# Expert results added onto the output in memory by the scatter, instead of stored, reloaded and added at the end

**Profiler page.** How to read it: one execution, slowest core, us unless ns; L and a number is a source line. 1 busy time by engine, 2 the same in 40 slices (tenths; PEclk the granted TensorE clock), 3 DMA queues, 4 the chain that set the end, 5 groups by cost and what they waited for, 6 DMA issues and landing times.

```text
span 676.8 us, 14140 instructions
## 1 busy us (share of the span) xinstructions
PE 616.0 (91%) x4031; PEld 544.6 (80%) x4032; DVE 513.7 (76%) x1703; ACT 391.4 (58%) x1127; POOL 262.6 (39%) x246
## 2 busy tenths in 40 slices
PE   3999999999989999996999999999997999999930
PEld 2788789888868988885888888888897999999930
DVE  5788788979868897884889798899678555656625
ACT  2577577756747775673676677676743444444410
POOL 4665332252163226124321621622445644444420
PEclk9999999999999999997999999999999999999985
DMA  9225000000010000000000000001113222222239
GB/s 263 64 64 150 23 1 1 10 25 0 2 33 0 0 8 24 0 3 24 13 1 1 32 1 1 29 5 32 33 44 96 75 63 63 56 59 66 59 115 282
DMA packets 42019, 30.91 MB, mean 46 GB/s; under 512 B 4992, under 2 KB 39392, under 8 KB 41952
## 3 DMA queue, kind: packets, MB, share of 16 engines
q1 hardware_dynamic: 37600, 21.16, 12.1%
q0 software_dynamic: 4352, 8.99, 3.9%
HBM read 17.93 MB, written 12.21 MB: 45 GB/s over the span
## 4 chain that ended last, share of the span: by engine, by line
PE 56%; issue 17%; DVE 10%; POOL 7%; DMA 3%; SPq 3%; ACT 3%; POOLq 0%; DVEq 0%
PE bank L499 9%; PE bank L503 9%; PE bank L500 9%; PE bank L575 6%; PE bank L751 6%; PE bank L589 5%; PE bank L594 4%; POOL qT L399 4%; PE bank L740 3%; DVE pr L1041 3%; POOL xs_dram L388 2%; SPq L363 2%; DVE pr L1028 1%; PE bank L725 1%; PE bank L556 1%
## 5 line engine op out<-in xcount | busy, mean ns | idle before, releaser
L399 POOL TENSOR_TENSOR qT<-qT_in,qT 128x512 fp32r<-128x512 f32 x64 | 84.8, 1326 | 216.7 <-ACT qT L830 215.1
L835 ACT ACTIVATE pr<-pr,nmax 128x128 f32<-128x128 f32 (+3 forms) x256 | 142.5, 559 | 39.0 <-DVE nmax L1028 36.9
L1028 DVE CUSTOM_DVE_ANT_0 pr<-bank,cst 128x128 f32<-128x128 f32 (+3 forms) x256 | 117.3, 489 | 48.2 <-PE bank L503 43.9
L843 ACT COPY pT<-bank 128x128 f32<-128x128 f32 (+3 forms) x256 | 105.4, 422 | 83.7 <-PE bank L575 81.2
L575 PE MATMUL bank<-cst,pr 128*128 128x128 f32 x640 | 104.6, 276 | 5.8 <-issue 5.5
L1041 DVE TENSOR_SCALAR pr<-pr,rinv 128x128 f32<-128x128 f32 (+3 forms) x256 | 102.2, 444 | 2.5 <-DVE rinv L1037 0.3
L474 POOL DMA_INDIRECT y_dram<-pr,wgu_in x72 | 69.1, 960 | 78.9 <-ACT pr L927 75.0
L589 PE MATMUL bank<-pT,vw 128*128 128x384 f32 (+2 forms) x384 | 95.1, 384 | 0.0
L575 PEld LDWEIGHTS bank<-cst,pr 128*128 128x128 f32 x640 | 79.1, 141 | 19.4 <-issue 8.9
L589 PEld LDWEIGHTS bank<-pT,vw 128*128 128x128 f32 x384 | 71.4, 190 | 24.3 <-issue 0.3
L499 PE MATMUL bank<-kT,qT 128*128 128x256 f32 (+2 forms) x192 | 81.5, 424 | 0.7 <-POOL qT L399 0.3
(11 more groups left out here) (152 smaller groups left out, 1229.5 us busy)
## 6 DMA issues: line engine op xcount, KB each, us to landing
wgu_in<-xs_dram SPq DMA_DIRECT2D x72, 65.0 KB, 1.9
x_all<-L_attn_x SPq DMA_DIRECT2D x8, 256.0 KB, 4.3
pT<-y_dram SPq DMA_DIRECT2D x8, 256.0 KB, 4.7
vw<-y_dram SPq DMA_DIRECT2D x8, 256.0 KB, 5.4
out<-x_all SPq DMA_DIRECT2D x8, 256.0 KB, 4.1
wgu_in<-L_ffn_Wg SPq DMA_DIRECT2D x9, 176.0 KB, 2.3
wgu_in<-L_ffn_Wu SPq DMA_DIRECT2D x9, 176.0 KB, 2.4
wd_sb<-L_ffn_Wd SPq DMA_DIRECT2D x2, 576.0 KB, 6.6
```

Source lines behind the costliest of these rows:

```text
L399: pool.tensor_tensor(qT[1][:, h % 2, :], qT_in[:, h % 2, :], qT[0][:, h % 2, :].bitcast(F32), ALU.subtract).then_inc(pool_ql, 1)
L835: act.activation(p, p, ACT.Exp, bias=nmax[:, h % 2, qt:qt + 1], scale=-1.0, accum_out=rsum[:, h % 2, qt:qt + 1]).then_inc(act_p, 1)
L843: act.copy(pT[:, h % 2, 0:qt + 1, qt * 128:(qt + 1) * 128], t_bank[qt % 2][:, 0:(qt + 1) * 128].rearrange("p (k q) -> p k q", q=128)).then ...
L1028: dve.tensor_tensor_reduce(out=pr[:, h % 2, PR[qt]:PR[qt + 1]], in0=s_bank[qt], in1=cst[:, C_MASK + T - w:C_MASK + T], scale=-SCALE, scala ...
```

**Starting point.**

| | before |
|---|---|
| measured time, median | 678.16 us |
| profiled execution, span | 676.8 us |
| TensorE (PE) busy | 616.0 us, 91% |
| VectorE (DVE) busy | 513.7 us, 76% |
| ScalarE (ACT) busy | 391.4 us, 58% |
| GpSimd (POOL) busy | 262.6 us, 39% |
| result scatters, line 474 | 72, 955 ns each on GpSimd (median) |
| first and last result scatter start | 492.9 and 650.9 us |

**Computes.**

```python
x = x + _L0_attn_ref(_layernorm(x), Wq, bq, Wkv, bkv, Wo)
x = x + _L0_ffn_ref(_layernorm(x), Wr, Wg, Wu, Wd)

# _L0_ffn_ref: T = 4096 tokens, H = 128, E = 9 experts, I = 352, TOP_K = 2
probs = softmax(x @ Wr)
topk_w, topk_idx = top_k(probs, 2)
topk_w = topk_w / sum(topk_w)
cw = zeros((T, E)).at[arange(T)[:, None], topk_idx].add(topk_w)
gate = silu(einsum('th,ehi->tei', xf, Wg))
hidden = gate * einsum('th,ehi->tei', xf, Wu)
out = einsum('tei,eih,te->th', hidden, Wd, cw)
```

**Modification.** The output gets spare rows of its own behind the 4096 tokens (the host's wrapper leaves them off), and both results of a token have the same destination row, the token's row of `out`. SyncE stores x after attention into `out` sequence by sequence during the attention part (the last sequence in the first part of the expert stage), and zeros into the spare rows. A result scatter adds its rows onto `out`. As two tiles can hold the same token, scatters are put in order: each waits until the scatter two tiles before has landed; and, through a small table `free_tab` that VectorE computes with the tile tables and GpSimd reads four entries at a time, it waits for the landing of the one just before where the expert changes (for early tiles where it rises). `y_dram`, its reloads, the final adds and the final stores are gone; the kernel ends when all scatters have landed.

```diff
@@ -28,7 +28,7 @@
 from concourse import mybir
 
 F32, F32R = mybir.dt.float32, mybir.dt.float32r
-BF16, I32 = mybir.dt.bfloat16, mybir.dt.int32
+BF16, I32, U16 = mybir.dt.bfloat16, mybir.dt.int32, mybir.dt.uint16
 ALU = mybir.AluOpType
 ACT = mybir.ActivationFunctionType
 AX = mybir.AxisListType
@@ -53,7 +53,7 @@
 SPARE = TILES - TOPK * NTOK // 128
 PADS = E + SPARE
 XS_ROWS = E * CAP + SPARE * 128
-Y_ROWS = TOPK * NTOK + PADS * 128
+OUT_ROWS = NTOK + PADS * 128
 SCATTERS = QT * TOPK
 GROUPS = TILES // NX
 
@@ -78,7 +78,8 @@
 C_LE = C_THR + NT
 C_J = C_LE + E * E
 C_CAP = C_J + TILES
-C_END = C_CAP + E
+C_FREE = C_CAP + E
+C_END = C_FREE + TILES
 
 
 def constants():
@@ -95,9 +96,11 @@
     c[:, C_J:C_J + TILES] = np.arange(TILES)
     c[:, C_CAP:C_CAP + E] = CAP * np.arange(E)
 
+    c[:, C_FREE:C_FREE + TILES] = 16 * ((np.arange(TILES) - 1) // NX)
+
     t, k = np.arange(QT)[:, None], np.arange(TOPK)[None, :]
-    pairs = (k * NTOK + t * 128 - T).reshape(1, -1) + p[:, None]
-    pads = TOPK * NTOK + 128 * np.arange(PADS)[None, :] + p[:, None]
+    pairs = (0 * k + t * 128 - T).reshape(1, -1) + p[:, None]
+    pads = NTOK + 128 * np.arange(PADS)[None, :] + p[:, None]
     dest = np.concatenate([pairs, pads], 1).astype(np.int32)
 
     pos = np.arange(T, dtype=np.float32)[:, None]
@@ -119,7 +122,6 @@
             return ctx.enter_context(nc.semaphore(name))
 
         xs_dram = nc.dram_tensor("xs_dram", (XS_ROWS, ROW), F32, kind="Internal").ap()
-        y_dram = nc.dram_tensor("y_dram", (Y_ROWS, D), F32, kind="Internal").ap()
 
 
         cst = sb("cst", [128, C_END])
@@ -203,6 +205,8 @@
         rowf = sb("rowf", [128, TILES])
         row_tab = sb("row_tab", [128, TILES], I32)
         e_tab = sb("e_tab", [128, TILES], I32)
+        turn = sb("turn", [128, TILES])
+        free_tab = sb("free_tab", [128, TILES], U16)
         fill_i = sb("fill_i", [128, E], I32)
 
 
@@ -228,9 +232,6 @@
 
         wq_in, wkv_in, wo_in, wvT, wo_sum = carve(
             pT_flat, [(1, H * D), (1, 2 * D), (1, H * D), (1, D), (1, H * D // 2)])
-
-        vw_flat = vw[:, :, :].rearrange("p k n -> p (k n)")
-        y_in = [[f[:, b * T:(b + 1) * T] for f in (pT_flat, vw_flat)] for b in range(B)]
 
         bank = [ctx.enter_context(nc.psum_tensor(f"bank{i}", [128, 512], F32)) for i in range(8)]
 
@@ -276,8 +277,7 @@
         y_out = [sem(f"y_out{i}") for i in range(NX)]
         m_xT = sem("m_xT"); m_g = sem("m_g"); m_u = sem("m_u"); m_hT = sem("m_hT"); m_y = sem("m_y")
         m_xTc = sem("m_xTc"); m_sg = sem("m_sg"); m_hid = sem("m_hid"); m_hTc = sem("m_hTc"); m_ys = sem("m_ys")
-        y_ld = [sem(f"y_ld{i}") for i in range(B)]
-        dve_fin = sem("dve_fin"); out_st = sem("out_st")
+        out_x = sem("out_x"); out_x7 = sem("out_x7"); spare_out = sem("spare_out")
 
         LD_KV, LD_Q, LD_O = 16 * 4, 16 * 2, 16 * 3
         LD_MOE = 16 * IC
@@ -316,9 +316,20 @@
                 sp.dma_start(wd_sb[0:n, :, c, :],
                              wd[:, c * 128:c * 128 + n, :].rearrange("e i n -> i e n")).then_inc(ld_moe, 16)
 
+            ov = out[0:NTOK, :].rearrange("(n p) d -> p n d", p=128)
+
+            def store_x(b, landed):
+
+                sp.wait_ge(dve_var[1], b + 1)
+                sp.dma_start(ov[:, b * QT:(b + 1) * QT, :], xs3[:, b * QT:(b + 1) * QT, :]).then_inc(landed, 16)
+
             sp.wait_ge(pad_ready, 1)
+            sp.dma_start(out[NTOK:OUT_ROWS, :].rearrange("(m p) d -> p m d", p=128),
+                         padrows[:, :, 0:D]).then_inc(spare_out, 16)
             sp.dma_start(xs_dram[E * CAP:XS_ROWS, :].rearrange("(m p) r -> p m r", p=128),
                          padrows[:, E:PADS, :]).then_inc(pad_out, 16)
+            for b in range(B - 1):
+                store_x(b, out_x)
             sp.wait_ge(dve_tab, 1)
 
             def table_entries(table, at, n, limit):
@@ -341,6 +352,7 @@
             sp.wait_ge(rows_free, B - 1)
             load_group(0)
             load_group(1)
+            store_x(B - 1, out_x7)
 
             sp.wait_ge(dve_tab, 2)
             for n in range(0, E, 3):
@@ -357,16 +369,7 @@
 
             for i in range(NX):
                 sp.wait_ge(y_out[i], 16 * GROUPS)
-            for b in range(B):
-                for k in range(TOPK):
-                    lo = k * NTOK + b * T
-                    sp.dma_start(y_in[b][k].rearrange("p (t d) -> p t d", d=D),
-                                 y_dram[lo:lo + T, :].rearrange("(t p) d -> p t d", p=128)).then_inc(y_ld[b], 16)
-            ov = out.rearrange("b (t p) d -> p (b t) d", p=128)
-            for b in range(B):
-                sp.wait_ge(dve_fin, b + 1)
-                sp.dma_start(ov[:, b * QT:(b + 1) * QT, :], xs3[:, b * QT:(b + 1) * QT, :]).then_inc(out_st, 16)
-            sp.wait_ge(out_st, 16 * B)
+            sp.wait_ge(spare_out, 16)
 
 
         @block.gpsimd
@@ -467,28 +470,54 @@
             release(B - 2)
             rstds(B - 1, 1)
 
-            def results(g, i):
+            def turns(g, i):
+                return nc.values_load_multi_w_load_instructions(
+                    free_tab[0:1, bass.ds(g * NX + i, 4)], engines=(mybir.EngineType.Pool,), min_val=16,
+                    max_val=16 * (GROUPS + 2), skip_runtime_bounds_check_because="made of counts of tokens")[1]
+
+            def landed(g, i, before):
+
+                pool.wait_ge(y_out[(i - before) % NX], 16 * (g + (i - before) // NX) + 16)
+
+            def results(g, i, turn):
                 pool.wait_ge(m_ys, g * NX + i + 1)
                 if not isinstance(g, int):
                     passed(pool)
+                if not isinstance(g, int) or g > 0 or i > 1:
+                    landed(g, i, 2)
+                if not isinstance(g, int) or g > 0 or i > 0:
+
+                    pool.wait_ge(y_out[(i - 1) % NX], turn)
+                    passed(pool)
                 pool.indirect_dma_start(
-                    y_dram[:, :], bass.IndirectOffsetOnAxis(ap=xs[:, i, D:D + 1].bitcast(I32), axis=0),
-                    ys[:, i, :], None).then_inc(y_out[i], 16)
-
+                    out[:, :], bass.IndirectOffsetOnAxis(ap=xs[:, i, D:D + 1].bitcast(I32), axis=0),
+                    ys[:, i, :], None, compute_op=ALU.add).then_inc(y_out[i], 16)
+
+            pool.wait_ge(dve_tab, 1)
+            pool.wait_ge(spare_out, 16)
+            pool.wait_ge(out_x, 16 * (B - 1))
             for i in range(NX):
+                if i % 4 == 0:
+                    t = turns(0, i)
                 if i == 6:
 
                     pool.wait_ge(dve_gap, B)
                     pool.tensor_tensor(e2[:, :], euler[:, :], gap[:, :], ALU.pow).then_inc(pool_e2, 1)
-                results(0, i)
+                results(0, i, t[i % 4])
 
             for i in range(NX):
+                if i % 4 == 0:
+                    t = turns(1, i)
                 if 3 <= i < 3 + SCATTERS // 2:
                     dispatch(B - 1, 2 * (i - 3), 2 * (i - 3) + 2)
-                results(1, i)
+                results(1, i, t[i % 4])
+            pool.wait_ge(dve_tab, 3)
+            pool.wait_ge(out_x7, 16)
             with pool.Fori(2, GROUPS) as g:
                 for i in range(NX):
-                    results(g, i)
+                    if i % 4 == 0:
+                        t = turns(g, i)
+                    results(g, i, t[i % 4])
 
 
         @block.tensor
@@ -1160,7 +1189,17 @@
                 link(dve.scalar_tensor_tensor(out=rowf[:, 0:n], in0=ej[:, 0:n], scalar=float(CAP), in1=st[:, 0:n],
                                               op0=ALU.mult, op1=ALU.add))
                 dve.tensor_copy(row_tab[:, at:at + n], rowf[:, 0:n])
-                dve.tensor_scalar(e_tab[:, at:at + n], ej[:, 0:n], float(E - 1), None, ALU.min).then_inc(dve_tab, 1)
+                link(dve.tensor_scalar(e_tab[:, at:at + n], ej[:, 0:n], float(E - 1), None, ALU.min))
+                after = max(at, 1)
+                if early:
+                    dve.memset(free_tab[:, 0:1], 0)
+                link(dve.tensor_tensor(turn[:, after:at + n], e_tab[:, after:at + n], e_tab[:, after - 1:at + n - 1],
+                                       ALU.is_gt if early else ALU.not_equal))
+                link(dve.scalar_tensor_tensor(out=turn[:, after:at + n], in0=turn[:, after:at + n], scalar=16.0,
+                                              in1=cst[:, C_FREE + after:C_FREE + at + n], op0=ALU.mult,
+                                              op1=ALU.add))
+                dve.tensor_scalar(free_tab[:, after:at + n], turn[:, after:at + n], 16.0, None,
+                                  ALU.max).then_inc(dve_tab, 1)
 
             def early_tiles():
 
@@ -1331,12 +1370,6 @@
             m_hidden_t(GROUPS - 1, NX - 1)
 
 
-            for b in range(B):
-                dve.wait_ge(y_ld[b], 16 * TOPK)
-                xb = x_all[:, b * T:(b + 1) * T]
-                link(dve.tensor_tensor(xb, xb, y_in[b][0], ALU.add))
```

(6 more changed lines are left out.)

**Predicted.** TensorE was taken to bound the expert stage, and a tail behind it to go: 678.2 - 23.6 + 1.3 for later landing + about 1.5 of lag at the end = 657.4 us. Predicted 657.5 us, range 654 to 670.

**Effect.** Change in run time: +3.8%.

The changed kernel takes 702.84 us (median, 701.88 to 704.29), the one before 678.02 us on the same chip. The ratio is 1.0378, with a 95% interval of 1.0337 to 1.0419. The profiled execution has a span of 702.4 us against 676.8 before. The clock granted to TensorE is not the cause: its mean is 0.983 of full speed after and 0.975 before.

The account below looks back on a forecast made before the run.

Parts of the forecast that it names:

- All of the tail goes: After the last scatter lands: reloads, adds and store, 23.6 us between 653.2 and the span's end at 676.8, all go.
- The adding scatter's price: Each result scatter on GpSimd: landing 1 to 1.5 us later than the plain 2.3, about 3.5 us from its start.
- a few us that the buffers hide: Beside the dispatches, GpSimd runs back to back at 1.26 us a scatter; waits there add a few us, hidden by buffers.
- The steady part: Expert stage: two scatters in flight need about 3.5 + 0.3 us for two tiles, TensorE gives 4.14, so TensorE still bounds.
- a change of expert costs GpSimd 1.5 to 2 us each time, but eight tile buffers hide it: Scatter waits at expert changes: 1.5 to 2 us each, hidden by eight buffers (16 us) unless in the last tiles.
- The rival: Adding scatter takes 5.5 us or more, two in flight give one per 2.9 us: about 704 us; chance of slower 0.11.

Follow-up runs that it names:

- no order: Changed kernel with second results in rows of their own and both waits for earlier scatters gone, adding scatter kept: 665.25 us, ratio 0.9818 to the kernel before.

**Why the prediction was wrong.**

The main cause of the slowdown is the wait of a scatter for the landing of the scatter just before it, which an add makes 4.1 us long from start to start, where TensorE delivers a tile every 2.07 us. With these waits removed (and the second results in rows of their own, so that nothing needs them) the kernel took 668.4 us instead of 702.8; they cost 34.5 us. 14.1 us of that are seven waits among tiles 1 to 8 that nothing needs: with only these removed the kernel took 688.7 us.

- **"All of the tail goes" held.** Reloads, adds and stores are gone. From the last scatter's start to the end of the span it is 6.6 us instead of 25.9, a gain of 19.3. I had forecast some 22, as I let the span end with the last landing; it goes on for 3.3 us after it (the last scatter starts at 695.76 and needs 3.3 us). The trace shows what ends last there: a closing DRAIN (the last thing in GpSimd's program), which was there before the change too (duration in ns three times, start in us; first before, then after):

```profile
L114 POOLq DRAIN  x1: 5862/5862/5862, 650.8 to 650.8; - x1
L117 POOLq DRAIN  x1: 6522/6522/6522, 695.6 to 695.6; - x1
```

  Before, it ended at 656.7 under the reloads, where it cost nothing. Now it ends at 702.1, last of all.
- **The adding scatter's price was estimated well.** I had said a landing about 3.5 us after the start; it is 3.3, against 2.2 for a plain one. What I had not counted is that it also holds GpSimd for 1.56 us instead of 0.96. Beside the dispatches, where GpSimd issues back to back, tiles 8 to 16 take 26.9 us even with no order, and 23.0 both before and with a plain write; with the order they take 29.2. I had put the price there at a few us that the buffers hide; it showed in full in that stretch.
- **The steady part was close.** I had put two tiles at 3.8 us against TensorE's 4.14, a small margin. Measured are mostly 4.1 to 4.3 us: 3.3 of landing, and 0.6 to 0.9 from the landing to the next start, which I had taken as 0.3. By itself this costs little: with this wait alone, and the second results in rows of their own, the kernel was 1.4% faster than the one before (ratio 0.9864, 0.9822 to 0.9906).
- **The step that failed: "a change of expert costs GpSimd 1.5 to 2 us each time, but eight tile buffers hide it".** The 2 us were right (4.12 instead of 2.07 to 2.3 between starts). The buffers were wrong: my sum put these waits at nothing, and they cost 34.5 us. A buffer hides a delay (a slip) only if the late engine can run faster than the tiles come and give it back before the next one. Beside the wait for the scatter two before, scatters start every 2.1 to 2.2 us, not faster than TensorE's 2.07, so each slip stays. The slips add up until all eight buffers wait for a landing, and TensorE waits for loads: 17.1 us in 15 waits between 560 and 696 us, and none in that part before the change.

  The ten changes from tile 17 on, at 4.12 us instead of 2.30, make 18.2 of the 20.4 us that tiles 16 to 71 lost; with the waits for the one just before removed the part took 118.4 us instead of 137.0. That slips can be given back, and are not here, two runs show: with plain writes and the same waits the slips were given back (16 to 71 in 116.1 us, and 669.3 us in all), and with the seven needless waits among tiles 1 to 8 removed the 14.1 us saved there came out whole at the end.

  What is not shown is how much of a slip would come back with the waits for the one just before kept and the wait for two before removed: no run has that. GpSimd alone can start an adding scatter every 1.86 us, 0.2 us a tile faster than TensorE, so that an estimate is that slips of 2 us, five or six tiles apart, would come back by half.
- **What I overlooked in the diff.** The entries of `free_tab`, the landings that a scatter waits for, are raised to at least 16 (`ALU.max` with 16.0). For tiles 1 to 8 the value without a change of expert would be 0; raised to 16 it asks for the landing of the tile just before. So all of the first group runs one scatter at a time, at about 4.2 us, though only tile 4 changes expert: 33.6 us for eight tiles instead of 18.5.
- **The rival.** I had given about 704 us, for a landing of 5.5 us or more and a chain of two in flight. That its number is close to the result is luck, as its mechanism was not there: landing took 3.3 us, and the wait for two before, which it blamed, cost by itself some 3 us (668.4 against 665.3 us, with overlapping intervals). How much it adds by keeping late scatters from catching up is the open point above.

Whether the waits could simply be dropped is something that no run here tries between tiles that share a token. The Trainium skill ("DMA: Bandwidth & Descriptors", Rules for kernel authors) states that an accumulating DMA reads its destination and writes it later, with nothing that holds the bytes between, and says to wait for the earlier DMA's semaphore. By that rule two tiles that share a token must be kept in order, as the change does; the variants without waits were given separate rows for that reason.

**What to carry to other kernels.**

When a tail is moved into a loop, write down for the engine that takes it the interval with every wait in it, and compare it with the loop's own interval; a spare buffer hides a delay that comes again and again only if that engine is clearly faster than the loop, and here it had 2.1 to 2.2 us against 2.07. A wait for one's own last DMA costs landing plus reaction, here 4.1 us for an add, so ask whether the order can be had without it: separate destinations with the same adds took 665.3 us, though this leaves out the sum of a token's two results. And look for what the old tail covered: GpSimd's closing DRAIN, which ends some 6 us after its last scatter starts, came to light only when it was gone. Read the limits and clamps in a table of wait values as carefully as its formula: one floor cost 14 us.

**What the runs showed of the hardware.**

- An adding indirect scatter of 128 rows of 512 bytes holds GpSimd for 1.56 us and lands 3.3 us after its start; a plain one takes 0.96 and 2.2 us.
- It also moves in smaller pieces. The software queue had 4352 packets with plain scatters and 12416 with adding ones, for the same 8.99 MB. That is 8064 more over 72 scatters, 112 each: the trace has 16 packets of 4096 bytes for each plain scatter and 128 of 512 bytes, one a row, for each adding one (and in both 16 of 4 bytes). The queue's share of the DMA engines' time was 4.1% in the variant with plain writes and 9.6% in that with only the wait for two before, whose span is within 4 us.
- From a landing to the start of the scatter that waited for it, 0.6 to 0.9 us pass on GpSimd in the adding kernels. In the chain of the changed kernel (start us, us, what):

```profile
673.30 3.28 DMA out<-pr,wgu_in
676.58 0.03 POOLq L288
676.61 0.52 issue
677.13 0.03 POOLq L483
677.17 0.04 issue
677.23 0.08 issue
```

Most of the 0.78 us between the landing at 676.58 and the start at 677.36 is one piece of 0.52 us in which no recorded wait ends.
- GpSimd's closing DRAIN ends 6.4 us after the start of the last scatter in the four kernels with adding scatters, about 3.1 us after that scatter has landed, and 5.7 to 5.8 us after it in the two with plain ones.
